# Value products of two attentions in three batches, from eight probability buffers

## What was changed

In both attentions the value products of 13 key tiles are issued in three batches: in layer 0 behind score tiles 4, 8 and 12, in the cross attention behind 4, 8 and, for the last five, tile 1 of the following group. Layer 0 has four more probability buffers; they lie where the gate weights will be, whose load moves to the end of the last pair, and the raw constants come in chunks through a two-slot buffer. The denominators' sums stand right behind the last batch, in the bank `mi` instead of `pv`. The first half of the next pair's key projection is issued at the end of the pair before, and ScalarE, VectorE and GpSimd take keys and queries in another order. One maximum product per tile replaces the uneven list. In the cross attention a maximum is taken over two banks of 512 columns in one instruction (7 steps per group for 13), and the scores have two banks.

```diff
-CPARTS = 13
-LEAD = 5
-MAX_AT = {5: (0,), 6: (1, 2), 7: (3,), 8: (4, 5), 9: (6,), 10: (7,)}
+CSTEPS = 7
+STEP_AT = (0, 1, 3, 4, 6, 7, 9)
+CROSS_PV = {1: (-5, 0), 4: (0, 4), 8: (4, 8)}
+MAX_AT = {5: (0,), 6: (1,), 7: (2,), 8: (3,), 9: (4,), 10: (5,), 11: (6, 7)}
+PV_AT = {4: (0, 4), 8: (4, 8), 12: (8, 13)}
...
+        probx = place("probs_more", [P, 4, 512], F32, [top[0] - 4 * (4 * DC * D + PAIRS * D)])
...
+        def pslot(n):
+
+            return prob[:, n % 8] if n % 8 < 4 else probx[:, n % 8 - 4]
+
...
+        def max_step(t):
+
+            return t // CSTEPS, t % CSTEPS, X[t % 2]
 
...
+            def load_constants(n):
+
+                k = slice(4 * n, min(4 * n + 4, N_R))
+                sp.dma_start(craw_const[:, n % 2, 0:k.stop - k.start], io["const_r"][:, k]).then_inc(craw_in[n % 2].handle, 16)
...
+                for n in (2 * p - 4, 2 * p - 3):
+                    if 2 <= n < CHUNKS:
+                        sp.wait_ge(const_copied.handle, const_copied.at(n - 2))
+                        load_constants(n)
+
+            sp.wait_ge(const_copied.handle, const_copied.at(CHUNKS - 1))
+            for dst, name in ((wo, "wo"), (wm, "wm"), (wmT, "wmT")):
...
+            sp.dma_start(wg[:], io["wg"]).then_inc(wg_in.handle, 16)
...
-                    if kt in (1, 2) and p < PAIRS - 1:
-                        keys(i + 1, 1 - p % 2, kt - 1)
+                        pool.tensor_tensor(acc[:, 0], acc[:, 0], pslot(KT * p + kt), ALU.add).then_inc(prob_added.handle, 1)
+                    if kt in (1, 3) and p < PAIRS - 1:
...
+                    n = KT * p + kt
                     act.wait_ge(st_mm.handle, st_mm.at(i, kt + 1))
-                    if kt < 4:
-                        act.wait_ge(pv_mm.handle, pv_mm.at(i, 0))
-                        act.wait_ge(prob_added.handle, prob_added.at(i, 0))
-                    else:
-                        act.wait_ge(pv_mm.handle, pv_mm.at(i, kt - 3))
-                        act.wait_ge(prob_added.handle, prob_added.at(i, summed(kt - 4)))
-                    act.activation(prob[:, kt % 4], ST[kt % 2][:], ACT.Exp, scale=HD0 ** -0.5).then_inc(p_exp.handle, 1)
-
+                    if n >= 8:
+                        before, k = divmod(n - 8, KT)
+                        act.wait_ge(pv_mm.handle, pv_mm.at(before, k + 1))
+                        act.wait_ge(prob_added.handle, prob_added.at(before, summed(k)))
+                    act.activation(pslot(n), ST[n % 2][:], ACT.Exp, scale=HD0 ** -0.5).then_inc(p_exp.handle, 1)
+
+                j, side = i + 1, 1 - p % 2
+                first = 0 if p else 1
                 for kt in range(KT):
                     probs(kt)
                     if p < PAIRS - 1:
-                        if kt == 1:
-                            queries(i + 1, 1 - p % 2)
-                        if kt == 1:
-                            keys(i + 1, 1 - p % 2, 0)
-                        if kt == 2:
-                            keys(i + 1, 1 - p % 2, 1)
+                        if kt in (first, first + 1):
+                            head_keys(j, side, 0, kt - first)
+                        if kt == 3:
+                            queries(j, side)
                         if kt == 4:
-                            dup_queries(i + 1, 1 - p % 2)
+                            keys(j, side, 1)
+                        if kt == 5:
+                            dup_queries(j, side)
                     if kt % 2 and v_tile(p, kt - 1):
                         if p == 0 and kt == 5:
                             act.wait_ge(types_read.handle, types_read.at(0))
                         values(*v_tile(p, kt - 1), MI)
                     if kt in (6, 11) and 2 * p + (kt == 11) < CHUNKS:
...
             def sums(i):
 
-                pe.wait_ge(pv_out.handle, pv_out.at(i))
                 pe.wait_ge(prob_added.handle, prob_added.at(i))
+                if i:
+                    pe.wait_ge(recip.handle, recip.at(i - 1))
                 for h in range(2):
-                    m = mm(PV[64 * h:64 * h + 64, NT:2 * NT], ones[:, 0:64], acc[:, 0, h * NT:(h + 1) * NT])
+                    m = mm(MI[64 * h:64 * h + 64, NT:2 * NT], ones[:, 0:64], acc[:, 0, h * NT:(h + 1) * NT])
                 m.then_inc(sum_mm.handle, 1)
 
             def pair(p):
@@ -1018,10 +1039,13 @@
 
                 def scores(kt):
 
-                    pe.wait_ge(p_exp.handle, p_exp.at(i, max(0, kt - 1)))
+                    n = KT * p + kt
+                    if n >= 2:
+                        before, k = divmod(n - 2, KT)
+                        pe.wait_ge(p_exp.handle, p_exp.at(before, k + 1))
...
+                more = p < PAIRS - 1
...
                 for kt in range(KT):
                     scores(kt)
-                    if kt == 1 and p:
-                        sums(i - 1)
-                    if p < PAIRS - 1:
-                        if kt == 1:
+                    if more:
+                        if kt == 1 and p == 0:
+                            prep_k(1, 1, 0)
+                        if kt == 2:
+                            if p:
+                                pe.wait_ge(recip.handle, recip.at(i - 1))
                             prep_q(i + 1, 1 - s)
-                            prep_k(i + 1, 1 - s, 0)
-                        if kt == 2:
+                        if kt == 3:
                             prep_k(i + 1, 1 - s, 1)
                         if kt % 2 and v_tile(p, kt - 1):
                             d, c = v_tile(p, kt - 1)
@@ -1064,23 +1089,25 @@
                             prep_v(c, MI)
                         for n in MAX_AT.get(kt, ()):
                             max_part(i + 1, 1 - s, n)
-                    if kt == KT - 1 and p < PAIRS - 1:
-                        if v_tile(p, 4):
-                            d, c = v_tile(p, 4)
-                            pe.wait_ge(v_read.handle, v_read.at(d, VS if c < VS else VT))
-                        pe.wait_ge(q_lo.handle, q_lo.at(i + 1))
-                        pe.wait_ge(q_hi.handle, q_hi.at(i + 1))
-                        shifts(i + 1)
-                    if kt >= 2:
-                        pv(kt - 2)
-                pv(KT - 2)
-                pv(KT - 1)
+                    for v in range(*PV_AT.get(kt, (0, 0))):
+                        pv(v)
+                if more:
+                    if v_tile(p, 4):
+                        d, c = v_tile(p, 4)
+                        pe.wait_ge(v_read.handle, v_read.at(d, VS if c < VS else VT))
+                    pe.wait_ge(q_lo.handle, q_lo.at(i + 1))
+                    pe.wait_ge(q_hi.handle, q_hi.at(i + 1))
+                sums(i)
+                if more:
+                    shifts(i + 1)
+                if p < PAIRS - 2:
+                    prep_k(i + 2, s, 0)
...
+            def cross_max(t):
+
+                gr, step, bank = max_step(t)
+                if step == 0:
                     pe.wait_ge(qg_read.handle, qg_read.at(gr))
-                if g >= 3:
-                    pe.wait_ge(mc2_read.handle, mc2_read.at(0, g - 2))
-                if m < 12:
-                    t = mm(bank, qb2[gr % 3][:, h], ks2[gr][:, c * 512:(c + 1) * 512])
+                if t >= 2:
+                    pe.wait_ge(mc2_read.handle, mc2_read.at(0, t - 1))
+                if step < 6:
+                    c = slice(step // 2 * 512, step // 2 * 512 + 512)
+                    for n in range(2):
+                        m = mm(bank[:, n * 512:(n + 1) * 512], qb2[gr % 3][:, step % 2 * 2 + n], ks2[gr][:, c])
                 else:
                     for h in range(4):
-                        t = mm(bank[:, h * HEADW:(h + 1) * HEADW], qb2[gr % 3][:, h], ks2[gr][:, 1536:1536 + HEADW])
-                t.then_inc(mc2_mm.handle, 1)
+                        m = mm(bank[:, h * HEADW:(h + 1) * HEADW], qb2[gr % 3][:, h], ks2[gr][:, 1536:1536 + HEADW])
+                m.then_inc(mc2_mm.handle, 1)
...
-                if g == 4:
-                    cross_queries(1)
-                cross_max(g)
-                if g == CPARTS + 1:
-                    cross_shifts(0)
+            cross_max(0)
+            cross_max(1)
+            cross_queries(1)
+            for t in range(2, CSTEPS):
+                cross_max(t)
+            cross_max(CSTEPS)
+            cross_shifts(0)
+            cross_max(CSTEPS + 1)
             for n in range(4 * KT):
                 gr, kt = n // KT, n % KT
                 if kt == 0:
                     pe.wait_ge(sc_set.handle, sc_set.at(gr))
-                if kt == 12 and gr < 3:
-                    cross_shifts(gr + 1)
-                pe.wait_ge(pc_exp.handle, pc_exp.at(0, max(0, n - 2)))
-                mm(st_bank(n), ks2[gr][:, kt * P:(kt + 1) * P], qb2[gr % 3][:].rearrange("p h n -> p (h n)")).then_inc(sc_mm.handle, 1)
-                cross_max(CPARTS + LEAD + n)
+                pe.wait_ge(pc_exp.handle, pc_exp.at(0, max(0, n - 1)))
```

(124 more changed lines are left out.)

28 lines of the change are left out of this document (9 added, 19 removed).

## The program it belongs to

```
# layer 0: 16 heads of 64
q = layernorm(x) @ Wq * 64 ** -0.5
k, v = split(media @ Wkv)
attn = softmax(where(mask, q @ k.T, neg_inf))
x = x + tanh(attn_gate) * ((attn @ v) @ Wo)
x = x + tanh(ff_gate) * (gelu(layernorm(x) @ W1) @ W2)
# layer 1: attention over the context, gate, rms norm (layer 3 is the same)
# layer 2: causal self-attention, 16 heads of 16, then
cq = heads(rms_norm(h) @ cq_w)             # 16 heads of 8
ck, cv = heads(encoder_outputs @ ckv_w)
h = h + (softmax(cq @ ck.T / sqrt(8)) @ cv) @ cdense_w
# then two gated MLPs, chosen by token type
```

## Baseline

| what | us |
|---|---|
| measured time, median of 2 runs (486.64 to 486.95) | 486.8 |
| profiled execution, its own time | 473.86 |
| its span, slowest core (all cores 468.3 to 472.1) | 472.1 |
| PE busy, 2730 products | 418.2 |
| DVE busy / ACT busy / POOL busy | 261.5 / 218.3 / 163.6 |
| POOL L573, adds of probabilities, x68, one of them 1.283 | 87.2 |
| ACT L701, exponentials of layer 0, x104, one 0.597 | 60.6 |
| DVE L1525, row maxima of layer 0, x64, one 1.022 | 64.0 |
| DVE L1822, row maxima of the cross attention, x48, one 0.687 | 31.5 |
| PE `pv<-probs,v`, x416 | 64.3 |

### Its profile

One profiled execution on the slowest core, in us unless ns is written; L12 is line 12 of the kernel. 1 busy time (PEld: TensorE's weight loads), 2 busy tenths in 40 slices (PEclk: granted clock), 3 DMA queues, 4 the chain that ended last, 5 costly groups with the idle time before them and its releaser, 6 DMA issues.

```text
span 472.1 us, 6981 instructions; the slowest of 8 cores (468.3 to 472.1 us)
## 1 busy us (share of the span) xinstructions
PE 418.2 (89%) x2730; PEld 303.2 (64%) x2730; DVE 261.5 (55%) x404; ACT 218.3 (46%) x403; POOL 163.6 (35%) x154
## 2 busy tenths in 40 slices
PE   0689999999999999999988699898769999989693
PEld 0576666767676676655766588797644444469592
DVE  3976667776777676863321444444659664243213
ACT  2537576666657574744200234507214776711110
POOL 1799838392948475764140003301000000000000
PEclk9979999999999999999989799999988999989858
DMA  7971000100000070004082000000073000000000
GB/s 206 190 244 31 2 17 1 29 0 18 2 17 1 0 241 1 1 18 162 1 245 121 1 0 1 0 2 0 1 264 137 1 1 1 2 0 2 0 1 11
DMA packets 5937, 23.34 MB, mean 49 GB/s; under 512 B 1040, under 2 KB 3088, under 8 KB 4752
## 3 DMA queue, kind: packets, MB, share of 16 engines
q1 hardware_dynamic: 5904, 22.89, 16.1%
HBM read 22.76 MB, written 0.13 MB: 48 GB/s over the span
## 4 chain that ended last, share of the span: by engine, by line
PE 78%; DVE 13%; ACT 3%; DMA 2%; issue 2%; POOL 1%; SPq 1%; ACTq 0%; POOLq 0%; DVEq 0%
PE x L880 24%; PE st L880 23%; PE pv L880 23%; PE mi L880 7%; DMA mask_ints<-in_mask 2%; DVE max_cross L1822 2%; DVE prob_sums L1798 1%; POOL rstd_work L558 1%; DVE bn_stats L1614 1%; DVE max_parts L1698 1%; DVE recip_sum L1718 1%; PE x L1003 1%; ACT cq_blocks L842 1%; DVE k_hi_lo L1472 0%; DVE max_parts L1525 0%
## 5 line engine op out<-in xcount | busy, mean ns | idle before, releaser
L573 POOL TENSOR_TENSOR prob_sums<-prob_sums,probs 128x512 f32<-128x512 f32 x68 | 87.2, 1283 | 19.0 <-ACT probs L701 13.6
L701 ACT ACTIVATE probs<-st 128x512 f32<-128x512 f32 x104 | 60.6, 597 | 55.0 <-PE st L880 49.6
L1525 DVE TENSOR_REDUCE max_parts<-x 128x1 f32<-128x832 f32 x64 | 64.0, 1022 | 26.9 <-PE x L880 26.6
L880 PE MATMUL pv<-probs,v 128*64 128x256 f32 x416 | 64.3, 401 | 1.4 <-DVE recip_sum L1632 1.4
L880 PE MATMUL st<-q_hi_hi,k_hi_lo 128*128 128x256 f32 x208 | 62.7, 326 | 1.3 <-ACT sin_t L678 1.1
L880 PEld LDWEIGHTS st<-q_hi_hi,k_hi_lo 128*128 128x128 f32 x208 | 39.0, 188 | 35.9 <-issue 26.4
L558 POOL TENSOR_TENSOR rstd_work<-rstd_work 128x2 f32<-128x2 f32 x6 | 4.2, 698 | 156.0 <-DVE rstd_work L1469 156.0
L880 PE MATMUL st<-q_lo_shift,k_hi_rows 128*128 128x256 f32 x208 | 53.5, 281 | 0.0
L880 PEld LDWEIGHTS st<-q_lo_shift,k_hi_rows 128*128 128x128 f32 x208 | 39.3, 189 | 0.0
L1822 DVE TENSOR_REDUCE max_cross<-x 128x1 f32<-128x512 f32 x48 | 31.5, 687 | 13.1 <-PE x L880 13.0
L1472 DVE TENSOR_TENSOR k_hi_lo<-x,k_hi_lo 64x832 fp32r<-64x832 f32 x32 | 32.7, 1023 | 7.7 <-ACT k_hi_lo L631 7.4
(11 more groups left out here) (282 smaller groups left out, 870.4 us busy)
## 6 DMA issues: line engine op xcount, KB each, us to landing
w_gate_up<-in_wgu SPq DMA_DIRECT2D x1, 3072.0 KB, 13.2
const_r_raw<-in_const_r SPq DMA_DIRECT2D x1, 2432.0 KB, 13.3
w_ff<-in_w SPq DMA_DIRECT2D x2, 1024.0 KB, 8.4
w_qk<-in_wqk SPq DMA_DIRECT2D x1, 2048.0 KB, 12.2
w_pair<-in_w SPq DMA_DIRECT2D x8, 192.0 KB, 3.2
w_down<-in_wdn SPq DMA_DIRECT2D x1, 1536.0 KB, 17.8
w_o<-in_wo SPq DMA_DIRECT2D x1, 1024.0 KB, 7.9
w_gate<-in_wg SPq DMA_DIRECT2D x1, 1024.0 KB, 11.2
```

Of the source, the lines that this page charges most:

```text
L573: pool.tensor_tensor(acc[:, 0], acc[:, 0], prob[:, kt % 4], ALU.add).then_inc(prob_added.handle, 1)
L701: act.activation(prob[:, kt % 4], ST[kt % 2][:], ACT.Exp, scale=HD0 ** -0.5).then_inc(p_exp.handle, 1)
L880: return pe.matmul(out, lhsT, rhs, start=start, stop=stop, skip_group_check=True)
L1525: dve.tensor_reduce(mxs[:, qt, h, half:half + 1], X[n % 2][:].rearrange("p (c n) -> p c n", c=2)[:, :, 0:QUART], AX.XY, ALU.max).then_inc( ...
```

## Expected

TensorE's instruction stream was taken to bound both attentions. About 18.5 us saved in layer 0's pairs and 2 to 3 us in the cross attention summed to 21 us, giving 466 us, range 457 to 476 us.

## Measured

The kernel now needs 1.4% more time.

The changed kernel is slower by 1.4%: the ratio of its time to that of the kernel before is 1.0136 (95% interval 1.010 to 1.017), some 6 us. The profiled execution took 479.75 us, 473.86 before.

What follows compares the result with a forecast made beforehand.

Steps and rivals of the forecast that it cites:

- a tile's value products cost 0.35 us less behind another's: Both attentions: one tile's value products cost 0.78 us alone, 0.43 directly behind another tile's, so each merged tile saves 0.35.
- nine switches fewer save TensorE 3.15 us per pair: Layer 0: three batches replace ten lone value batches, one of three tiles and one of sums, saving 3.15 of 25.0 us.
- all but 0.65 us of the 3.15 us saved per pair reach the time: Layer 0: after 0.65 us of waits, 2.5 us saved in each of seven pairs, 1 in the last, about 18.5 us.
- the reordering is neutral: Layer 0 pairs: the forecast gave the new order of keys and queries on the other engines no cost of its own.
- the sums at the pair's end: Layer 0: additions come onto the path, a pair grows from 25.0 to 26.5 us, giving 499 us; chance of slower 0.03.
- The cross attention: 2 to 3 us forecast as gain: Cross attention: shorter TensorE steps and wider maxima gain 2 to 3 us, with ScalarE then setting the pace.
- The danger of two score banks: Cross attention: ScalarE will pace TensorE's shorter steps, the more so with two score banks for three; no size of its own.
- The moved loads have time enough: The loads that the change moves were expected to have time enough; no cost was counted for them.

## Looking back

### Why the prediction was wrong

The prediction said 466 us, 21 us less; the kernel became slower by a ratio of 1.0136, some 6 us. "Pairs" below are the eight pairs of heads of layer 0, "inner part" the cross attention from its first score product to the end of its last value product.

- **Main cause.** TensorE's time for value products did shrink, and two other parts of the change took more than that back. In layer 0 VectorE makes the low half of later weights (1.0 to 1.5 us in nearly all pairs) between two row maxima for which TensorE waits. With that step one maximum earlier, the eight pairs took 185.4 us instead of 191.8, some 1.3 us of it because the short stretches at the lower clock went too. In the cross attention the maxima by pairs of banks take the third score bank away. With single-bank maxima and three score banks, and the batches kept, its inner part took 46.4 us instead of 55.1. With both taken back the kernel ran at 0.9755 of the time before (0.971 to 0.980).
- **That a tile's value products cost 0.35 us less behind another's: right.** A batch of four tiles took 1.88 us after the change, 1.87 by the forecast (0.78 us for a tile alone, 0.43 for one behind another's). The Trainium skill (TensorEngine Tiling (Array Packing), Key Properties) says that a change of the tiling mode, not merely of the tile, drains TensorE; the value products use 64 output columns, the scores 128, and the 0.35 us of a switch agree with it.
- **That nine switches fewer save TensorE 3.15 us per pair: too much.** TensorE's busy time of a pair fell by 2.0 us, from 25.0 to 23.0. Where the other 1.15 us went isn't shown.
- **That all but 0.65 us of the 3.15 us saved per pair reach the time: the step that failed.** It compared VectorE's busy time, 18.9 us, with a pair of 21.85 us and took the rest for slack. But the work is a chain: ScalarE's key copies, VectorE's low halves, eight maxima of 1.02 us, the shift, the next pair's scores. The chain has parts on TensorE as well, and while that makes four or five value tiles it makes no maximum product (VectorE idle for 2.2 or 2.5 us each time). With the batches alone in the old order the pairs went from 24.5 and 25.5 us to 24.3 and 25.0, and only the last one, which prepares no successor, gained 2.7, where 1 had been forecast. Eight pairs gave 4.5 us instead of 18.5. With VectorE's maxima taken over half the columns, in that order, they went to 22.9 and 24.2, and the eight together from 185.3 to 177.6: part of what holds the pair is VectorE's time.
- **That the reordering is neutral: not asked at all, and it decided.** In the new order a pair took 25.1 us whatever it had to project. The prediction named the sums at the pair's end as the danger. They stayed in place in the kernel that ran at 0.9755, at pairs of 23.7 and 24.7 us, so they are not what made the change lose; whether they cost a little wasn't tried.
- **The cross attention: 2 to 3 us forecast as gain, 3.1 us and 0.9 in the lead lost.** The danger of two score banks was named but not priced, and neither was the gain of the batches by itself. The batches alone gave 5.3 us (52.0 to 46.7); two score banks for three took back 4.8 (to 51.5), with TensorE's waits for exponentials up from 0.2 to 3.9 us; the two-bank maxima and the clock took 3.6 more (to 55.1), most of it with the clock (53.3 to 53.4 us on the cores at 0.93, 55.0 to 55.4 at 0.89 to 0.90).
- **The moved loads have time enough: right.** TensorE's list of waits holds none for a transfer but the one at the start; the stretch with the output product even shrank from 13.4 to 12.6 us.

### What to carry to other kernels

When the busiest engine has no idle time, its saved work is worth only as much as the next chain lets through; add up that chain with its parts on all engines instead of comparing busy shares. Gathering small products into batches pays where a third score bank or more buffers let the next engine work through the batch (5.3 us here), and pays little where a chain needs that engine in between (0.2 to 0.5 us of a pair of 25). Side work with no hurry belongs into the idle time of its engine ahead of a long wait, not between two steps for which another engine waits.

### What the hardware showed unexpectedly

The same low-half step of VectorE took 0.55 us in the kernel before and 1.48 us in the changed one, where it started 0.22 us after a GpSimd addition that was under way (128.76 and 128.98). Of the changed kernel's 48 such steps (six pairs on eight cores), 44 took 1.02 to 1.52 us, and each of these ended 0.41 or 0.42 us after the addition that was under way when it started. In the kernel with the step one maximum earlier, 44 of the 48 took 0.55 us; most of them began with no addition under way or with one all but over. The Trainium skill (SBUF — State Buffer, Who interferes with whom) says that a VectorE instruction with two inputs in SBUF contends with a GpSimd instruction that reads SBUF, that the ports they share are under an exclusive lock, and that the order of issue decides who is held up; the steps agree, as they finish soon after the addition and the next addition begins only when they are nearly through.

TensorE's clock was 1.00 in all pairs before. After the change, five of the eight cores had a short stretch, one of them two, at the lower of the two levels (1.2 GHz) in the pairs. Core 1 before, in and after its own (length; busy of PE, PEld, DVE, ACT, POOL; granted clock, DMA share, GB/s):

```profile
182.00:185.00 3.00, 1.30 (x9) 0.95 (x8) 3.00 (x4) 0.88 (x2) 2.62 (x2) 1.00 0.00 0
185.20:188.60 3.40, 3.40 (x19) 2.04 (x19) 2.70 (x5) 0.60 (x1) 0.00 (x0) 0.51 0.00 0
190.00:193.00 3.00, 2.79 (x19) 2.38 (x18) 2.50 (x3) 0.97 (x3) 0.00 (x0) 1.00 0.02 5
```

TensorE had been busy for 1.30 of 3.00 us, waiting 1.70 us for a maximum, and then ran at 0.51; the five value tiles took 3.5 us (185.97 to 189.49) instead of 2.3. That pair lasted 26.3 us instead of 25.1. Core 3 waited 1.68 us at the same place (131.44) and kept its clock, so such a wait does not always bring the fall. Over the cross attention's inner part the changed kernel's granted clock was 0.89 to 0.93 on the eight cores, 0.97 to 1.00 in the kernel before. So waits inside a dense stretch can cost twice.
